# Layer 3's delta rule in 32 by 32 blocks, a pack of weights one place earlier in the load queue, and one expert's scaling on another engine

## The chip, the cores and the metric

The kernel runs on the eight cores of one Trainium2 chip. Each core takes 8 of the 64 batch rows through the whole network, with its own copy of the weights' traffic; the cores don't exchange anything. The metric is the device time of the slowest core in microseconds. A core has a TensorE for matrix products, VectorE, ScalarE and GpSimd for elementwise work, SyncE for issuing loads, SBUF for working data and eight PSUM banks for the results of products.

## The reference, cut to what matters

A tower of four layers over 128 rows per core (8 batch rows times 16 tokens) of 128 numbers. A masked token projection of 5000 inputs makes the rows; then each layer adds an attention part and an expert part, each on normalized rows. Two parts matter here. The experts of the first layer (eight of them, the two best weighed in) normalize each expert's result:

```python
for e in range(E):
    h = jax.nn.relu(xf @ w1[e] + b1[e]) @ w2[e] + b2[e]
    y = _layernorm(xf + h, gamma[e], beta[e])
    w = jnp.sum(jnp.where(idx == e, gates, 0.0), axis=-1)
    out = out + w[:, None] * y
```

The attention part of the last layer is a delta rule over 16 tokens, with 8 heads of 64:

```python
def step(mem, inp):
    q_t, k_t, vh_t, e_t, a_t = inp
    y_t = jnp.einsum('bhvk,bhk->bhv', mem, q_t)
    kn = k_t / jnp.maximum(jnp.linalg.norm(k_t, axis=-1, keepdims=True), 1e-12)
    err = jnp.einsum('bhvk,bhk->bhv', mem, kn) - vh_t
    ...
    decay = a4 * eye - e4 * (kn[:, :, :, None] * kn[:, :, None, :])
    mem = jnp.einsum('bhvk,bhkl->bhvl', mem, decay) - e4 * (err[:, :, :, None] * kn[:, :, None, :])
    return (mem, y_t)
```

## The kernel before

All engines run one program each, in an order written out by hand; they wait for each other on named signals (`done("name", n)`).

**Loads.** SyncE issues all loads on one queue. `tok_sp` (lines 230 to 256) streams the token weights, then `natf`, pack 1 (1180 KB, with the first layer's vectors), the weights of experts 0 to 5 (`expert_load`, 512 KB each) and pack 2 (1005.5 KB, with what layer 1's attention needs). When the token stage has freed its buffers, expert 6 follows, then half of pack 3 (2387 KB), then expert 7, whose buffer is free when expert 0 is done, and so on.

**Who waits for pack 2.** On TensorE, `a1_prep_pe` stands between the first layer's attention and the first expert part: three small products of layer 1's weights, 6 passes since a float32 product is two passes, then 8 passes that only keep the engine at work, then the transpose of the normalized rows and the router's product (`ln_pe`, `f0_pe`). Whatever holds `a1_prep_pe` holds these. GpSimd's `a1_prep_pool` waits for pack 2 as well.

**First expert part.** `f0_pe` runs the up and down products of eight experts, 16 passes each. VectorE (`f0_dve`) adds bias and row (`zb`), takes the statistics, and GpSimd (`f0_scale_pool`) makes two steps for each expert: subtract the mean and multiply by the gate (line 927), multiply by gamma (line 928). ScalarE makes the reciprocal root. VectorE's `weigh` (line 891) multiplies by that and adds to `hN`. In the loop over experts it weighs expert x - 2 for x from 2 to 5, then expert 4 too; experts 5, 6 and 7 come behind the loop. Then the next norm starts (line 314), and with it layer 1.

**Delta rule.** In `a3_pe`, `a3_act` and `a3_dve` the rule is solved in blocks. Rows and columns belong to (batch row, token), so what links the tokens of one batch row is 16 by 16 and everything else is zero. The kernel keeps the heads' matrices as two blocks of 64 by 64 on the diagonal, 4 batch rows each: a matrix of 4 heads is a tile of 128x256, and x = 1 and 0 are the two halves of the heads. `by_heads` makes the products of keys with keys (`a3_g`) and of queries with keys (`a3_gq`). `turn` and `turn_back` transpose blocks by a product with the identity, `square` squares the matrix and applies it to the state in the same product (moving side of 64 + 64 columns), `fourth` applies the fourth power to the query side, and the last products (`a3_y`) apply that to the state. Between these, ScalarE copies banks to SBUF (`a3_n`, `a3_mw`, `a3_pw`; and `a3_yT`, 128x512, at the end) and VectorE updates the state (`state`) and the query side (`fourth_add`). TensorE runs the chains of x = 1 and x = 0 in turn. The output product is made in bank 6; the last expert part starts on it.

Of the kernel before, what the change touches and what calls it, by code (L numbers as in the profile page):

```python
# [15 lines left out]
D = 128  # L16
# [18 lines left out]
def pack_columns():  # L35
# [113 lines left out]
def build(nc, a, out):  # L149

    ctx = ExitStack()
    with ctx:
# [78 lines left out]
        def tok_sp(sp):  # L231
# [85 lines left out]
        def ln_dve(dve, o, c, between=None):  # L317
# [4 lines left out]
            if c == 7:  # L322
                dve.wait_ge(*done("a3_o"))
                h = bank(6, 0, 128)
# [513 lines left out]

        xb = big(11264, 8 * D).rearrange("p (e d) -> p e d", d=D)
# [41 lines left out]
        def f0_dve(dve, o):  # L881
# [15 lines left out]
            for x in range(8):  # L897
# [6 lines left out]
                o.tell(V.bn_aggr(st[:, 6:8], st[:, 0:6]), "f0_var")  # L904
# [18 lines left out]
        def f0_scale_pool(pool, o):  # L923
            for x in range(8):
                pool.wait_ge(*done("f0_var", x + 1))
                pool.wait_ge(*done("gates", 1))
# [707 lines left out]
        full = [big(1280, 256), big(1536, 256)]  # L1634
        mt, pt, mw = ([big(6400 + 512 * x + 256 * y, 256) for y in range(2)] for x in range(3))
        nu3 = [big(9472 + 512 * x, 512).rearrange("p (b c) -> p b c", b=4) for x in range(2)]
        y_ps = PS[:, 512:5 * 512].rearrange("p (k c) -> p k c", k=2)[:, :, 0:256].rearrange("p k (b c) -> p k b c", b=4)
# [4 lines left out]
        def nu_all(x):  # L1642

            return h4(bank(2 * x))
# [27 lines left out]
        def same4():  # L1672

            return W("same4").unsqueeze(1).unsqueeze(3).to_broadcast([128, 4, 4, T])

        def dec4(x):

            return dec.rearrange("p (g x) t -> p x g t", x=2)[:, x].unsqueeze(2).to_broadcast([128, 4, 4, T])
# [4 lines left out]
        def a3_pe(pe, o):  # L1683
# [43 lines left out]
            def turn_halves(to, left):  # L1727

                for b in range(4):
                    for h in range(2):  # L1730
                        r = slice(64 * h, 64 * h + 64)
                        last = mm(PS[r, to * 512 + b * 64:to * 512 + (b + 1) * 64], left[r, b], W("ident")[r, r], tile_position=(64 * h, 64 * h))
                return last

            def turn(x):

                pe.wait_ge(*done(f"a3_m{x}"))
                o.tell(turn_halves(5 + x, h4(mt[x])), f"a3_tr{x}")

            def square(x, lv):  # L1740
# [5 lines left out]
                o.tell(halves(2 * x, h4(mw[x] if lv else mt[x]), nu3[x], 128), f"a3_lv{x}")  # L1746

            def turn_back(x):

                pe.wait_ge(*done(f"a3_n{x}", 2))  # L1750
                o.tell(turn_halves(5 + x, nu3[x][:, :, 0:64]), f"a3_tr{x}")

            def fourth(x, right):

                o.tell(halves(5 + x, nu3[x][:, :, 0:64], h4(right[x])), f"a3_p4{x}")
# [25 lines left out]
            for x in (1, 0):  # L1781
                pe.wait_ge(*done(f"a3_u{x}", 3))
                pe.wait_ge(*done(f"a3_pp{x}", 2))
                for b in range(4):
                    for h in range(2):
                        r = slice(64 * h, 64 * h + 64)
# [489 lines left out]
```

## Time and profile before

| | us |
|---|---|
| runs | 345.34, 343.55, 345.24 |
| median | 345.24 |
| profiled execution | 345.31 |
| its span, slowest core (core 1) | 343.5 |
| spans of the eight cores | 336.1 to 343.5 |

Busy on core 1: TensorE 293.2 us (85% of the span), VectorE 213.1 (62%), ScalarE 143.9 (42%), GpSimd 30.1 (9%). The queue of the loads moves 76.20 MB. The token stage fills about the first 140 us and is ruled by loads; behind it the layers follow one behind the other, each a chain through the engines with expert parts full of products. Busy shares of whole spans say little here: each stage has its own limit. The granted clock is that of TensorE, as a share of 2.4 GHz; 0.50 is 1.2 GHz. A row of the timeline merges neighbouring instructions of one kind: start, time from the first's start to the last's end, engine, line, what is written and read, how many. Times of products are modelled at their ends and overlap.

### The profile page before, as it was taken

Reading aid. Unit: us, or ns where it says so; the run is one execution under the profiler, and the core shown is the slowest. Engines: PE = TensorE matmul, PEld = TensorE weight load, DVE = VectorE, ACT = ScalarE, POOL = GpSimd, SP = SyncE. Lnnn points to the kernel's source line nnn. Section 1 sums busy time; section 2 is a strip of 40 time slices with the busy share of each in tenths; the row PEclk is TensorE's granted clock in tenths of the full one; section 3 lists DMA queues with packets and bytes.
Section 4 is the critical chain, followed back from the end, with each engine's and each line's share of the span. In section 5 each row is a group of like instructions: output and inputs, shape, how many; then the busy total and the mean of one; then the engine's idle time right before and its main releaser. Section 6 shows DMA issues by size and latency. Waiting matters only on the chain.

```text
span 343.5 us, 8026 instructions; the slowest of 8 cores (336.1 to 343.5 us)
## 1 busy us (share of the span) xinstructions
PE 293.2 (85%) x3293; PEld 239.5 (70%) x3293; DVE 213.1 (62%) x458; ACT 143.9 (42%) x417; POOL 30.1 (9%) x57
## 2 busy tenths in 40 slices
PE   0326479998999899895998999999999999999997
PEld 0214258666757665654998889748898986889996
DVE  0446678977888897741455975497388868336122
ACT  2000001620341153250573654692568837548563
POOL 2000000000000000003064013164000000000000
PEclk9999999999999999997699999999999999999999
DMA  7999999999999999999174008990004850004870
GB/s 169 334 335 342 333 344 332 350 310 336 332 345 343 339 340 328 296 334 326 40 220 138 3 23 289 326 383 33 2 0 144 259 213 0 4 2 147 282 248 8
DMA packets 16167, 76.72 MB, mean 223 GB/s; under 512 B 1793, under 2 KB 2433, under 8 KB 15490
## 3 DMA queue, kind: packets, MB, share of 16 engines
q1 hardware_dynamic: 16130, 76.20, 66.8%
q8 instruction: 26, 0.43, 0.5%
q14 instruction: 11, 0.09, 0.1%
HBM read 76.13 MB, written 0.07 MB: 222 GB/s over the span
## 4 chain that ended last, share of the span: by engine, by line
PE 54%; DMA 25%; DVE 12%; SPq 3%; ACT 3%; issue 2%; POOL 1%; DVEq 0%; ACTq 0%; POOLq 0%
PE banks L182 53%; DMA big<-tok_w 19%; DMA weights<-pack 6%; DVE big L266 4%; SPq L229 3%; DVE big L1452 1%; PE banks L351 0%; POOL zt L927 0%; DVE big L1434 0%; ACT big L1855 0%; DVE stat L314 0%; DVE xT L334 0%; ACT hid L796 0%; ACT big L803 0%; DVE weights L568 0%
## 5 line engine op out<-in xcount | busy, mean ns | idle before, releaser
L266 DVE TENSOR_TENSOR big<-big,weights 128x1536 f32<-128x1536 f32 (+1 forms) x54 | 90.9, 1698 | 39.3 <-DMA big<-tok_w 38.4
L182 PE MATMUL banks<-weights 128*128 128x128 f32 (+4 forms) x632 | 88.3, 344 | 3.7 <-DMA weights<-pack 3.4
L182 PE MATMUL banks<-big,side 128*32 128x128 f32 x1248 | 53.6, 316 | 35.4 <-DVE big L266 35.1
L182 PEld LDWEIGHTS banks<-weights 128*128 128x128 f32 (+2 forms) x632 | 64.5, 180 | 26.5 <-issue 20.7
L182 PEld LDWEIGHTS banks<-big,side 128*32 128x32 f32 x1248 | 36.8, 125 | 47.4 <-DVE big L266 29.6
L310 ACT ACTIVATE stat<-stat,eps 128x1 f32<-128x1 f32 x11 | 3.3, 296 | 85.8 <-DVE stat L315 85.8
L182 PE MATMUL banks<-wslot,hid 128*128 128x128 f32 x280 | 36.9, 276 | 0.5 <-DVE zN L835 0.5
L182 PEld LDWEIGHTS banks<-wslot,hid 128*128 128x128 f32 x280 | 34.1, 193 | 0.9 <-ACT big L807 0.6
L182 PE MATMUL banks<-xT,wslot 128*128 128x128 f32 x240 | 34.0, 291 | 0.1
L182 PEld LDWEIGHTS banks<-xT,wslot 128*128 128x128 f32 x240 | 31.4, 206 | 0.5 <-DVE hid L821 0.3
L803 ACT ACTIVATE hid<-banks,weights 128x128 f32<-128x128 f32 x72 | 20.4, 372 | 8.1 <-PE banks L182 8.1
L835 DVE SCALAR_TENSOR_TENSOR hN<-banks,gate,hN 128x128 f32<-128x128 f32 x27 | 9.5, 351 | 22.3 <-PE banks L182 22.0
L539 ACT ACTIVATE weights<-banks 128x1024 f32<-128x1024 f32 x14 | 13.9, 1024 | 16.2 <-PE banks L182 16.2
L182 PE MATMUL banks<-big 64*64 64x64 f32 (+4 forms) x278 | 18.5, 256 | 1.1 <-DVE big L1446 0.4
L182 PEld LDWEIGHTS banks<-big 64*64 64x64 f32 (+2 forms) x278 | 12.8, 138 | 5.6 <-issue 2.6
L920 POOL TENSOR_TENSOR big<-weights,xN 128x1024 f32<-128x1024 f32 x1 | 2.3, 2337 | 154.2 <-DVE xN L329 154.2
L796 ACT ACTIVATE hid<-banks,weights 128x128 f32<-128x128 f32 x32 | 9.2, 371 | 11.1 <-PE banks L182 11.1
L182 PE MATMUL banks<-big,weights 128*128 128x128 f32 (+5 forms) x100 | 13.0, 300 | 0.4 <-ACT big L539 0.2
L803 ACT ACTIVATE big<-banks,weights 128x128 f32<-128x128 f32 x40 | 11.4, 367 | 3.1 <-PE banks L182 3.1
L182 PEld LDWEIGHTS banks<-big,weights 128*128 128x128 f32 (+5 forms) x100 | 10.4, 169 | 3.0 <-issue 1.7
L826 DVE SCALAR_TENSOR_TENSOR hid<-banks,nb,big 128x128 f32<-128x128 f32 x40 | 11.3, 344 | 1.3 <-ACT big L807 1.0
L182 PE MATMUL banks<-weights,big 64*64 64x64 f32 (+6 forms) x104 | 11.1, 267 | 0.8 <-ACT big L1845 0.4
(380 smaller groups left out, 353.1 us busy)
## 6 DMA issues: line engine op xcount, KB each, us to landing
big<-tok_w SPq DMA_DIRECT2D x51, 768.0 KB, 15.4
wslot<-ffn SPq DMA_DIRECT2D x31, 512.0 KB, 5.0
wslot<-ffn SPq DMA_DIRECT2D x8, 384.0 KB, 3.9
side<-ffn SPq DMA_DIRECT2D x5, 512.0 KB, 5.6
weights<-pack SPq DMA_DIRECT2D x1, 2387.5 KB, 15.3
weights<-pack SPq DMA_DIRECT2D x1, 2387.0 KB, 24.1
weights<-pack SPq DMA_DIRECT2D x1, 2052.5 KB, 19.4
weights<-tok_m SPq DMA_DIRECT2D x1, 1728.0 KB, 16.2
```

The lines of the kernel that those rows point to most:

```text
L182: return nc.tensor.matmul(o, l, r, start=start, stop=stop, skip_group_check=True, **kw)
L229: sp.dma_start(dst, src).then_inc(S[name], 16)
L266: o.tell(V.tensor_tensor(w, w, m.unsqueeze(2).to_broadcast([128, n, ET, D]), ALU.mult), "tok_masked")
L310: o.step(A.activation(dst, var, ACT.Ln, bias=eps[:, 0:1]))
L539: o.tell(A.activation(ex_of(g, cc), PS[:, b0 * 512:(b0 + 2) * 512], ACT.Exp), "a0_exp")
L796: last = A.activation(hid_slot(x)[:, f * 128:(f + 1) * 128], up(x, f), ACT.Relu, bias=W("f0_b1", 4 * e + f, 4 * e + f + 1))
L803: last = A.activation(dst[:, f * 128:(f + 1) * 128], up(x, f), func, bias=W(name, 4 * e + f, 4 * e + f + 1), scale=-1.0 if k == 2 else 1.0)
L826: last = V.scalar_tensor_tensor(out=hid_slot(x)[:, at], in0=up(x, f), scalar=nb2[:, 4 * e + f:4 * e + f + 1], in1=exp_slot(x)[:, at], op0= ...
L835: o.tell_step(V.scalar_tensor_tensor(out=sink, in0=result(x), scalar=g[:, e:e + 1], in1=sink, op0=ALU.mult, op1=ALU.add), "ffn_sum")
L920: o.tell(Q.tensor_tensor(xb[:, :, :], W("f0_b2").rearrange("p (e d) -> p e d", d=D), xN[:, :].unsqueeze(1).to_broadcast([128, 8, D]), ALU. ...
L1452: o.tell(V.tensor_tensor_scan(quarter(dA[c], q), quarter(dA[c], q), bank(4 + q), 0.0, ALU.mult, ALU.add), "a2_scan")
```

## The change

Three edits.

1. In the load queue pack 2 goes directly behind pack 1, ahead of experts 0 to 5.
2. First expert part, expert 7 (`OWN`): GpSimd multiplies expert 7's gamma by its gate once, when the gates are there, and no longer scales expert 7. VectorE makes the scaled term itself from mean and that product. Expert 4's weighing moves from inside the loop to behind it, behind expert 7's statistics.
3. Delta rule: the matrices are kept as four blocks of 32 by 32 (2 batch rows each), so a matrix of 4 heads is 128x128. `halves` becomes `pairs`, with tile positions (32h, 32h) for h from 0 to 3: a turn or a fourth power has 32 passes of 32 columns where it had 16 of 64; a square has 32 passes of 96 columns (32 of the matrix, 64 of the state) where it had 16 of 128. `by_heads` has 64 passes of 32 columns on tiles at (64x, 32h) where it had 32 of 64. The last products go to banks 1, 3, 4 and 6, and their copy is split: ScalarE takes banks 1 and 3, VectorE banks 4 and 6 (`a3_yT2`). The output product therefore moves from bank 6 to bank 0, the passes that keep TensorE at work in the last norm to bank 2, and the second expert of the last part waits for the copy of h out of bank 0, a wait that stood ahead of the third down product before.

```diff
             load(sp, WP[1][:, :], a["pack1"], "pack1")
+            load(sp, WP[2][:, :], a["pack2"], "pack2")
             for x in range(WSLOTS - 1):
                 expert_load(sp, x)
-            load(sp, WP[2][:, :], a["pack2"], "pack2")
...
             def weigh(x, before):
                 dve.wait_ge(*done("f0_rstd", x + 1))
-                dve.wait_ge(*done("f0_scaled", x + 1))
+                if x < OWN:
+                    dve.wait_ge(*done("f0_scaled", x + 1))
...
-                o.tell(V.bn_aggr(st[:, 6:8], st[:, 0:6]), "f0_var")
+                if x < OWN:
+                    o.tell(V.bn_aggr(st[:, 6:8], st[:, 0:6]), "f0_var")
+                else:
+                    o.tell_step(V.bn_aggr(st[:, 6:8], st[:, 0:6]), "f0_var")
+                    dve.wait_ge(*done("f0_gammag"))
+                    own = o.begin(V.scalar_tensor_tensor(out=zt[:, x % 4], in0=z, scalar=st[:, 6:7], in1=W("f0_gamma", x * D, (x + 1) * D),
+                                                         op0=ALU.subtract, op1=ALU.mult))
...
-                if x == 5:
-                    added = weigh(4, added)
-            for x in range(5, 8):
+            for x in range(4, 8):
+                if x == OWN:
+                    o.end(own)
                 added = weigh(x, added)
...
         def f0_scale_pool(pool, o):
-            for x in range(8):
+            pool.wait_ge(*done("gates", 1))
+            for x in range(OWN, 8):
+                w = W("f0_gamma", x * D, (x + 1) * D)
+                last = Q.tensor_scalar(w, w, gate[:, x:x + 1], None, ALU.mult)
+            o.tell(last, "f0_gammag")
+            for x in range(OWN):
...
-        def halves(to, left, right, n=64):
+        def pairs(to, left, right, n=32):
             for b in range(4):
-                for h in range(2):
-                    r = slice(64 * h, 64 * h + 64)
-                    last = mm(PS[r, to * 512 + b * n:to * 512 + (b + 1) * n], left[r, b], right[r, b], tile_position=(64 * h, 64 * h))
+                for h in range(4):
+                    r = slice(32 * h, 32 * h + 32)
+                    last = mm(PS[r, to * 512 + b * n:to * 512 + (b + 1) * n], left[r, b], right[r, b], tile_position=(32 * h, 32 * h))
...
                 for b in range(4):
-                    for h in range(2):
-                        c = slice(64 * h, 64 * h + 64)
+                    for h in range(4):
+                        c = slice(32 * h, 32 * h + 32)
                         for x in range(2):
                             r = slice(64 * x, 64 * x + 64)
-                            last = mm(PS[c, to[x] * 512 + b * 64:to[x] * 512 + (b + 1) * 64], kT[r, b, c], right[r, b, c],
-                                      tile_position=(64 * x, 64 * h))
+                            last = mm(PS[c, to[x] * 512 + b * 32:to[x] * 512 + (b + 1) * 32], kT[r, b, c], right[r, b, c],
+                                      tile_position=(64 * x, 32 * h))
...
-                o.tell(halves(2 * x, h4(mw[x] if lv else mt[x]), nu3[x], 128), f"a3_lv{x}")
+                o.tell(pairs(2 * x, h4(mw[x] if lv else mt[x]), nu3[x], 96), f"a3_lv{x}")
...
-            o.tell(A.activation(yT3.rearrange("p b (k c) -> p k b c", k=2), y_ps, ACT.Copy), "a3_yT")
+            o.tell(A.activation(yT3.rearrange("p b (k c) -> p k b c", k=4)[:, 0:2], y_ps[0], ACT.Copy), "a3_yT")
...
+            dve.wait_ge(*done("a3_y", 2))
+            o.tell(V.tensor_copy(yT3.rearrange("p b (k c) -> p k b c", k=4)[:, 2:4], y_ps[1]), "a3_yT2")
...
-            for x in range(first, first + 2):
-                up_pe(pe, o, x)
+            up_pe(pe, o, first)
+            pe.wait_ge(*done("a3_hcopy"))
+            up_pe(pe, o, first + 1)
```

## Rows read from the trace of the kernel before

**Rows 1.** The view of the cores: span and mean granted TensorE clock.

```profile
core 0: 336.1 us, clock 0.985
core 1: 343.5 us, clock 0.985
core 2: 342.1 us, clock 0.985
```

**Rows 2.** The chain that ended last, core 1: start us, us, what.

```profile
136.55 22.19 DMA weights<-pack
```

**Rows 3.** Stretches of core 1: length, busy (instructions) by engine, PEclk, DMA share, GB/s.

```profile
155.40:158.80 3.40, 0.05 (x2) 0.02 (x1) 0.89 (x3) 0.78 (x3) 1.49 (x1) 0.95 1.03 346
158.80:162.20 3.40, 3.40 (x15) 3.15 (x15) 0.00 (x0) 0.00 (x0) 1.91 (x7) 0.50 0.95 332
162.20:168.00 5.80, 5.26 (x25) 5.13 (x25) 2.76 (x15) 2.12 (x9) 0.00 (x0) 0.50 0.15 63
168.00:170.00 2.00, 2.00 (x17) 2.00 (x17) 0.26 (x2) 1.41 (x6) 0.00 (x0) 0.83 0.00 0
170.00:186.00 16.00, 16.00 (x141) 15.59 (x139) 9.56 (x37) 9.70 (x39) 10.15 (x16) 1.00 0.67 207
```

**Rows 4.** Timeline of core 1: norms ahead of the first and the last expert part.

```profile
156.72 0.41 DVE L329 TENSOR_SCALAR xN<-banks,stat 128x128 f32<-128x128 f32 x1 [0.67 <-ACT stat L311]
...
162.90 0.57 PE L182 MATMUL banks<-weights,xT 128*128 128x8 f32 x2 [0.54 <-DVE xT L334]
...
184.96 0.29 DVE L314 BATCH_NORM_STATS2 stat<-hN 128x6 f32<-128x128 f32 x1
...
306.41 0.41 DVE L329 TENSOR_SCALAR xN<-banks,stat 128x128 f32<-128x128 f32 x1 [0.67 <-ACT stat L311]
...
307.66 0.40 PE L182 MATMUL banks<-weights,xT 128*128 128x16 f32 x2 [0.45 <-DVE xT L334]
```

**Rows 5.** Timeline of core 0: the first expert part.

```profile
155.60 0.41 DVE L329 TENSOR_SCALAR xN<-banks,stat 128x128 f32<-128x128 f32 x1 [0.67 <-ACT stat L311]
155.80 1.83 PE L182 MATMUL banks<-weights 128*128 128x32 f32 x14 [1.49 <-DMA weights<-pack]
...
158.28 0.36 PE L182 MATMUL banks<-weights,xT 128*128 128x8 f32 x2 [0.54 <-DVE xT L334]
...
162.34 9.98 SPq L229 DMA_DIRECT2D wslot<-ffn  x6
...
175.77 0.79 POOL L927 TENSOR_SCALAR zt<-zb,zst,gate 128x128 f32<-128x128 f32 x1
...
177.19 0.35 DVE L891 SCALAR_TENSOR_TENSOR hN<-zt,zst,hN 128x128 f32<-128x128 f32 x1 [0.84 <-POOL zt L928]
177.58 0.29 DVE L314 BATCH_NORM_STATS2 stat<-hN 128x6 f32<-128x128 f32 x1
```

**Rows 6.** DMA issues of core 1 from 130 to 165 us: KB each, median us to landing.

```profile
wslot<-ffn SPq DMA_DIRECT2D x6, 512.0 KB, 17.1
...
weights<-pack SPq DMA_DIRECT2D x1, 1005.5 KB, 22.2
```

**Rows 7.** Timeline of core 2: the same norm.

```profile
156.81 0.41 DVE L329 TENSOR_SCALAR xN<-banks,stat 128x128 f32<-128x128 f32 x1 [0.67 <-ACT stat L311]
```

**Rows 8.** Timeline of core 1 in layer 3's attention.

```profile
288.47 0.69 PE L182 MATMUL banks<-big 64*64 64x64 f32 x32
288.57 0.28 ACT L1822 ACTIVATE big<-banks 128x128 f32<-128x128 f32 x1
...
288.99 0.29 DVE L1914 TENSOR_TENSOR big<-big 128x128 f32<-128x128 f32 x1
...
292.23 0.68 PE L182 MATMUL banks<-weights,big 64*64 64x64 f32 x16
...
292.75 1.92 PE L182 MATMUL banks<-big 64*64 64x128 f32 x32
...
292.96 0.39 ACT L1841 ACTIVATE big<-banks 128x256 f32<-128x256 f32 x1 [0.81 <-PE banks L182]
...
299.02 0.42 DVE L1954 TENSOR_TENSOR big<-big,banks 128x256 f32<-128x256 f32 x1 [0.17 <-PE banks L182]
...
303.38 0.60 ACT L1868 ACTIVATE big<-banks 128x512 f32<-128x512 f32 x1 [2.07 <-PE banks L182]
```

More of the change, by code:

```diff
@@ L323, in ln_dve @@
                 dve.wait_ge(*done("a3_o"))
-                h = bank(6, 0, 128)
+                h = bank(0, 0, 128)
             moments(o, h, stat[:, 0:6], stat[:, 6:8], "ln_var")
@@ L1633, in build @@
         las, ec, fb, dec = (big(5376 + 128 * x, 128).rearrange("p (h t) -> p h t", t=T) for x in range(4))
[L1634 to L1637, printed above, removed]
+        full = [big(1280, 128), big(1536, 128)]
+        mt, pt, mw = ([big(6400 + 512 * x + 256 * y, 128) for y in range(2)] for x in range(3))
+        nu3 = [big(9472 + 512 * x, 384).rearrange("p (b c) -> p b c", b=4) for x in range(2)]
+        y_ps = [PS[:, at * 512:(at + 4) * 512].rearrange("p (k c) -> p k c", k=2)[:, :, 0:128].rearrange("p k (b c) -> p k b c", b=4)
+                for at in (1, 4)]
         yT3 = big(11520, 512).rearrange("p (g n) -> p g n", g=4)
@@ L1737, in turn @@
                 pe.wait_ge(*done(f"a3_m{x}"))
-                o.tell(turn_halves(5 + x, h4(mt[x])), f"a3_tr{x}")
+                o.tell(turn_pairs(5 + x, h4(mt[x])), f"a3_tr{x}")
             def square(x, lv):
@@ L1745, in square @@
                     pe.wait_ge(*done(f"a3_mw{x}"))
-                o.tell(halves(2 * x, h4(mw[x] if lv else mt[x]), nu3[x], 128), f"a3_lv{x}")
+                o.tell(pairs(2 * x, h4(mw[x] if lv else mt[x]), nu3[x], 96), f"a3_lv{x}")
             def turn_back(x):
                 pe.wait_ge(*done(f"a3_n{x}", 2))
-                o.tell(turn_halves(5 + x, nu3[x][:, :, 0:64]), f"a3_tr{x}")
+                o.tell(turn_pairs(5 + x, nu3[x][:, :, 0:32]), f"a3_tr{x}")
             def fourth(x, right):
-                o.tell(halves(5 + x, nu3[x][:, :, 0:64], h4(right[x])), f"a3_p4{x}")
+                o.tell(pairs(5 + x, nu3[x][:, :, 0:32], h4(right[x])), f"a3_p4{x}")
             turn(1)
@@ L1865, in a3_act @@
                 act.wait_ge(*done(f"a3_p4{x}", 2))
[L1866 removed]
+                o.tell(A.activation(mw[x], bank(5 + x, 0, 128), ACT.Copy), f"a3_pw{x}")
             act.wait_ge(*done("a3_y", 2))
[L1868 removed]
+            o.tell(A.activation(yT3.rearrange("p b (k c) -> p k b c", k=4)[:, 0:2], y_ps[0], ACT.Copy), "a3_yT")
         def a3_dve(dve, o):
@@ L1929, in a3_dve @@
             dve.wait_ge(*done("a3_g"))
-            o.tell(V.tensor_tensor(mt[1], full[1], bank(6, 0, 256), ALU.mult), "a3_m1")
+            o.tell(V.tensor_tensor(mt[1], full[1], bank(6, 0, 128), ALU.mult), "a3_m1")
             dve.wait_ge(*done("a3_mvq"))
@@ L1935, in a3_dve @@
             o.step(spread(0))
-            o.tell(V.tensor_tensor(mt[0], full[0], bank(5, 0, 256), ALU.mult), "a3_m0")
+            o.tell(V.tensor_tensor(mt[0], full[0], bank(5, 0, 128), ALU.mult), "a3_m0")
             dve.wait_ge(*done("a3_norm"))
@@ L1943, in query @@
                 dve.wait_ge(*done("a3_gq"))
-                o.tell_step(V.tensor_tensor(pt[x_], full[x_], bank((4, 7)[x_], 0, 256), ALU.mult), f"a3_p{x_}")
+                o.tell_step(V.tensor_tensor(pt[x_], full[x_], bank((4, 7)[x_], 0, 128), ALU.mult), f"a3_p{x_}")
             def state(x_, lv):
                 dve.wait_ge(*done(f"a3_n{x_}", lv + 2))
-                u = nu3[x_][:, :, 64:128]
-                o.tell(V.tensor_tensor(u, u, nu_all(x_)[:, :, 64:128], ALU.add if lv else ALU.subtract), f"a3_u{x_}")
+                u = nu3[x_][:, :, 32:96]
+                o.tell(V.tensor_tensor(u, u, nu_all(x_)[:, :, 32:96], ALU.add if lv else ALU.subtract), f"a3_u{x_}")
             def fourth_add(x_, n):
                 dve.wait_ge(*done(f"a3_p4{x_}", n))
-                o.tell(V.tensor_tensor(pt[x_], pt[x_], bank(5 + x_, 0, 256), ALU.add), f"a3_pp{x_}")
+                o.tell(V.tensor_tensor(pt[x_], pt[x_], bank(5 + x_, 0, 128), ALU.add), f"a3_pp{x_}")
             state(1, 0)
@@ L1980, in f3_pe @@
                     up_pe(pe, o, x + 2)
-                if x == first + 2:
-                    pe.wait_ge(*done("a3_hcopy"))
                 down_pe(pe, o, x)
@@ L1991, in f3_act @@
             act.wait_ge(*done("ln_x", 7))
-            o.tell(A.activation(hN[:, :], bank(6, 0, 128), ACT.Copy), "a3_hcopy")
+            o.tell(A.activation(hN[:, :], bank(0, 0, 128), ACT.Copy), "a3_hcopy")
             act.wait_ge(*done("g_shift", 4))
@@ L2080, in _ @@
             a3_pe(pe, o)
-            ln_pe(pe, o, 7, 8, bank(0, 0, 128))
+            ln_pe(pe, o, 7, 8, bank(2, 0, 128))
             f3_pe(pe, o)
```

40 lines of the change are left out of this document (20 added, 20 removed), and 2 rows, old and new, of the table l3.

## The prediction

> **What bounds the kernel now.** I read the view of the cores first. The time is that of the slowest core, and the eight differ by more than this change could easily give: core 0 ends at 336.1 us, core 1 at 343.5, core 2 at 342.1 [rows 1]. Then the chain that ended last on core 1: the one long transfer behind the token stage is that of pack 2, 22.19 us from its issue at 136.55, so it lands at 158.74 [rows 2]. Then the stretches around it: TensorE does 0.05 us of work in 155.4 to 158.8; its granted clock is 0.95 there, 0.50 until 168.0, 0.83 in the next 2 us, and 1.00 behind that [rows 3]. So it falls from 2.4 to 1.2 GHz right behind an idle stretch that the pack made, and comes back in the middle of the first expert layer. Last the instructions of the same place on core 1 and on core 0, where the wait was short. On core 1 the normalized rows (xN) start at 156.72, the router's product 6.18 later, the next norm (stat) 28.24 later [rows 4]. On core 0 the same distances are 2.68 and 21.98 us, with a pack wait of 1.49 [rows 5]. Behind the next norm both need the same time to the end of their spans: 158.5 us (336.1 - 177.58, and 343.5 - 184.96). The spread between the cores is made in this one place. That is where the pack's move acts; the expert edit acts at the end of that layer, and the delta rule in the 25 us of layer 3's attention.
>
> **Pack 2 sooner.** It goes ahead of six experts, 3.1 MB of the same queue, which moves 332 to 346 GB/s there [rows 3]. It therefore lands some 9.3 us sooner: at about 149.5 on core 1, 5 us before TensorE wants it. The 14 passes behind the wait (1.83 us at full clock on core 0 [rows 5]) then run under the norm, which is being computed anyway. What is late next is the norm itself: xN, transpose, copy, product. Where nothing else holds it, the product starts 1.25 us behind xN's start (306.41 to 307.66 [rows 4]). So on core 0 the 2.68 become 1.25: 1.43 less. On core 1 the 6.18 become 1.25: 4.93 less, and the half clock goes too, since TensorE no longer stands still there: core 1 needs 22.06 us from product to next norm, core 0 19.30, so 2.76 more. Together 7.7 us on core 1 [rows 4, 5].
> The six experts land later by the pack's 1.03 MB, about 3.2 us. They landed a median 17.1 us from issues that began at 133, near 151 [rows 6]; now near 154. The first is wanted at 158 and then one per 1.8 us or slower, so I cost this at nothing; that cover is some 4 us. The load of the eighth expert goes out 4.06 us behind the router's product (162.34 against 158.28 [rows 5]). On core 1 that is now at 162, when half of pack 3 still has the queue: it thins out only between 162.2 and 168.0, with 63 GB/s on average [rows 3]. Its products are the twelfth of sixteen groups in a stage of 19 us, near 169, so I cost it at nothing too; if that cover is gone it costs 1 to 2 us.
>
> **The last first-layer expert on VectorE.** Today GpSimd scales expert 6 and then expert 7 in turn. Its first step for the last one starts at 175.77, VectorE's last sum waits for it at 177.19 (0.84 us idle), the norm follows at 177.58 [rows 5]. With gate and gamma multiplied together beforehand, VectorE makes the last term in one step of about 0.35 (the row of the last sum), GpSimd ends with expert 6 at 175.77, and the sums of experts 6 and 7, about 0.39 each, have to follow. The sums of experts 4 and 5 move behind the last statistics, which moves those up by one sum (0.35) but leaves them to be done. Expert 6's sum can't start before 175.85, expert 7's is 0.39 later, the norm 0.39 behind that: 176.7 at the earliest, instead of 177.58, 0.8 to 0.9 less. I take 0.8, with 0.4 and 1.1 as ends. The added product of gamma is one GpSimd step of 0.79 behind the gates; GpSimd waits for the first statistics then, and has per expert about a third of its time free.
>
> **The delta rule in 32 by 32 blocks.** Elementwise: copies and products of 128x256 become 128x128. VectorE 0.42 to 0.29, ScalarE 0.39 to 0.28 [rows 8]. Seven of these stand one behind the other (first copy, two powers, three additions or copies between fourth powers, the last addition): 0.8 us. The last copy of 128x512 (0.60) is split over two engines, each about 0.4: 0.2. Together 1.0.
> Products: each turn and each fourth power goes from 16 passes of 64 columns on two array tiles (0.68) to 32 passes of 32 columns on four. No row has passes of 32 columns on tiles of that shape. The nearest is the group of 32 passes of 64 columns on four tiles: 0.69 for twice the passes of 0.68 [rows 8], so the pace there goes by columns per tile. Upper bound of the new group: 0.69, as in that row. Lower bound: its pass-to-pass part halved, (0.69 - 0.27)/2 + 0.2, about 0.4. I take 0.50, nearer the lower, since the row shows no limit by number yet. Seven such groups stand on the chain: 1.3 less (0 to 1.9). The squares go from 128 to 96 columns, 1.92 for the two becomes about 1.5: 0.4 less. The two groups by heads have 64 passes instead of 32; one hides behind the wait for v, the other is on the chain: 0.2 more (0 to 0.5). The groups now differ in tile shape from each other (32x32, 64x32, 32x64); no row prices such a switch alone, I take 0.3, with 0 and 0.6 as ends. And the two halves x = 1 and 0 alternate on TensorE, so where one gets faster the other's chain is last; I take off 0.4 for that. Sum: 1.0 + 1.3 + 0.4 - 0.2 - 0.3 - 0.4 = 1.8 us less; with the bounds 0.0 to 2.6.
> The result moves from bank 6 to bank 0, so the second expert of the last layer waits for the copy of h, which is done while the first one's products run: nothing.
> A rule that speaks against this part: the Trainium skill, TensorE: Matmul & The Clock Gate, section "Wait — 56ns, not 53.3ns?", says that matmuls never start closer than about 25 ns, however small. The trace disagrees: 32 passes in 0.69 us are at most 22 ns apiece, the last one's full length counted in [rows 8]. By that rule of the Trainium skill a group of 32 would take about 1.0 us, seven of them 2.2 more instead of 1.3 less, and this part would lose about 2 us.
>
> **The sum.** The slowest core is no longer the one with the longest pack wait but the one with the latest norm, core 2 with xN at 156.81 [rows 7] (core 1 156.72). From xN to the next norm: 21.98 - 1.43 - 0.8 = 19.75. From there 158.5 - 1.8. Span: 156.81 + 19.75 + 156.7 = 333.3 against 343.5. Outside the span lie 345.31 - 343.5 = 1.8 us. Predicted 335.1; the profiled execution's 345.31 is as good as the median of the runs, 345.24, so nothing is to be corrected.
>
> **The rivals.**
> (a) Small passes don't get cheaper: groups of 32 cost 0.69 or more, as by the upper bound. Layer 3 gains nothing and the time is 336.9. At worst the pace per pass stays that of today's two-tile groups, (0.68 - 0.27)/15 = 27 ns [rows 8]: a group of 32 then takes 1.1, seven of them 2.9 more, the by-heads group on the chain 0.9 more, and the time is about 339.3. For it: no row shows a pace below 64 columns. Against: on four tiles twice the passes took the same time. Chance 0.17. (The floor of the Trainium skill's TensorE: Matmul & The Clock Gate, cited above, would give this worst case.)
> (b) The clock still falls on some core, for another short idle stretch (token stage or layer 3, where the products now leave gaps). Price from core 1: 2.8 us for about 7 us at half clock in a stage full of products [rows 3, 4]: 338. For it: core 0 too has a mean clock of 0.985, without the pack wait's fall. Against: its falls cost nothing that can be seen in 336.1. Chance 0.13.
> (c) The move doesn't do what it says: the queue serves transfers side by side, pack 2 still lands last, and only the other two parts count: 345.3 - 2.6 = 342.7. Against: the pack, last in the queue, landed 5 us behind the issue-to-landing of the experts before it. Chance 0.03.
> (d) Slower than before: the short products of layer 3 let TensorE's activity sink, the clock falls there and stays low through the last expert layer, 36 us full of products. Each microsecond at half clock costs about half of one; to eat up the 10 us gained it has to last more than 20 us. Were it low from 300 to the end, 18 us are lost: 353. The trace has full clock all through layer 3 now, with waits in it. Chance 0.02.
>
> **How the numbers follow.** Forecast 335.1 at 0.65, (a) 0.17, (b) 0.13, (c) 0.03, (d) 0.02. The forecast's own bounds: layer 3 from -2.6 to 0 gives 334.3 to 336.9, the start of the norm differs by 2 us between cores and so between executions: 332.5 to 337. (a) at its worst and (b) reach 339. Range 332.5 to 339. A difference of 0.5% is about what a measurement of this kernel can tell from no change. Faster by over 0.5% (below 343.5): all but (d) and a part of nothing else, 0.96; same 0.02; slower 0.02.
>
> **What would show it.** In the profile after: no wait of TensorE for the pack; clock 1.00 from 155 to 180 on the cores; 1.25 us from xN to the router's product; no VectorE wait for GpSimd ahead of the second norm, and 19.7 us from xN to it; the groups of 32 passes at 0.5; from 288 us' counterpart to the last copy 1.8 us less in layer 3. Wrong would be the forecast if the spread between the cores stays at 7 us, if an expert's load is waited for, or if the 32-pass groups take 0.7 and more.

## The result: 347.2 us, slower than before, and the profile after

The changed kernel took 347.24 us (median), the kernel before 344.41 on the same chip in the same hour: ratio 1.0063, 95% interval 1.0037 to 1.009. Seven of the 20 runs of the changed kernel and one of the 20 before were in a slower state (359 to 361 us): they are in these medians, not in the ratio (without them 346.62 against 344.40). The forecast was 335.1, the range 332.5 to 339. In the profiled execution the slowest core is core 7 with 344.7 us; the mean granted clock of the cores lies between 0.940 and 0.990.

First the part in which the forecast held. VectorE's rows of core 7: the write of xN behind the token stage, the statistics of the next norm, those ahead of and behind layer 3's attention.

```profile
159.75 0.41 DVE L329 TENSOR_SCALAR xN<-banks,stat 128x128 f32<-128x128 f32 x1 [0.67 <-ACT stat L311]
179.59 0.29 DVE L314 BATCH_NORM_STATS2 stat<-hN 128x6 f32<-128x128 f32 x1
...
273.08 0.29 DVE L314 BATCH_NORM_STATS2 stat<-hN 128x6 f32<-128x128 f32 x1
...
305.74 0.30 DVE L314 BATCH_NORM_STATS2 stat<-banks 128x6 f32<-128x128 f32 x1 [2.23 <-PE banks L182]
```

From xN to the next norm it is 19.84 us, on all eight cores within 0.01; before it was 21.98 on core 0 and 28.24 on core 1 [rows 4, 5]. The wait for the pack, the fall of the clock behind it and VectorE's wait for GpSimd are gone. But layer 3's attention, norm to norm, takes 32.66 us here and 30.50 to 32.66 on the eight cores. In the kernel before it is 26.75 to 26.77 (rows of another run of it are shown with e9 below).

On core 7 a part of this comes ahead of anything that was changed. These are the first products of layer 3 that the third edit touches, by_heads, on core 7 and on core 5:

```profile
284.57 0.76 PE L182 MATMUL banks<-big 64*32 64x32 f32 x64
```

```profile
278.93 0.76 PE L182 MATMUL banks<-big 64*32 64x32 f32 x64
```

They start 11.49 us behind the norm on core 7 and 10.01 behind it (268.92) on core 5. Between them and the norm core 7 has a stretch of 3.4 us from 279.9 at a granted clock of 0.50, core 5 has none. So about 1.5 us of core 7's 32.66 are due to a fall of the clock ahead of the first changed product. No other core of this profile has one there, though core 7 of e6 does; its cause is open.

Where the rest of layer 3's time goes is seen on core 5 (30.50 us). Windows of TensorE: length, busy time and passes, granted clock.

```profile
282.00:286.00 4.00, 3.39 (x198) 1.00 0.01 4
286.00:290.00 4.00, 2.29 (x134) 1.00 0.02 4
290.00:294.00 4.00, 2.28 (x166) 1.00 0.01 4
294.00:297.00 3.00, 1.82 (x59) 0.50 0.03 5
297.00:300.00 3.00, 3.00 (x14) 0.50 0.00 0
```

TensorE is busy for a little over half of 286 to 294, and then the clock falls to the lower level (1.2 GHz). The waits of the same core, 280 to 308, say what it stood still for:

```profile
PEld banks L182 <- issue: 4.9, 5, 1.8
PE banks L182 <- issue: 4.0, 3, 1.6
```

"issue" is time in which no semaphore was waited for. In the kernel before, the weight loads have 0.7 us of it in this layer, the products none. TensorE's timeline in the same place (start, us, passes, idle time before):

```profile
284.92 0.45 PE L182 MATMUL banks<-weights,big 32*32 32x32 f32 x32 [0.61 <-ACT big L1859]
285.30 0.76 PE L182 MATMUL banks<-big 64*32 64x32 f32 x64
285.99 0.45 PE L182 MATMUL banks<-weights,big 32*32 32x32 f32 x32
286.26 0.38 PE L182 MATMUL banks<-big 32*32 32x96 f32 x8
288.24 1.65 PE L182 MATMUL banks<-big 32*32 32x96 f32 x88 [1.60 <-issue]
...
291.80 1.55 PE L182 MATMUL banks<-big 32*32 32x32 f32 x122 [1.12 <-issue]
...
295.18 1.53 PE L182 MATMUL banks<-big 32*64 32x32 f32 x58 [1.31 <-issue]
```

The groups themselves are as quick as forecast: 32 passes in 0.45 us, 64 in 0.76. But three times TensorE stands still in the middle of a group: behind the eighth of a square's 32 passes, inside a fourth power, inside the y products. Nothing of the data can be late there. The DMA view of core 5, 280 to 300 us in 40 slices of 0.5 us, has one queue only:

```profile
DMA  0001000000010000001000000100000010000000
...
q8 instruction: 5, 0.08, 1.6%
```

These are five fetches of 16 KB of instructions, the last four 7 slices (3.5 us) apart. They begin at 285.98, 289.50 and 292.98, and TensorE goes on at 288.24, 291.80 and 295.18: 2.3, 2.3 and 2.2 us behind each. On the eight cores the products stand still in this way for 2.7 to 4.0 us in all (3.5 on core 7), two or three times on each. The page of the whole program has 8663 instructions in place of 8026 and 28 of these packets in place of 26.

### The profile page after: what moved, and what is told of

Its sections match the earlier page's. It is cut to its first block, busy times and chain, and to the rows that moved or that the text cites. A ratio compares the mean times of both kernels' runs of the same rounds, so it can differ in the third digit from the quotient of the medians.

```text
span 344.7 us, 8663 instructions; the slowest of 8 cores (338.4 to 344.7 us)
## 1 busy us (share of the span) xinstructions
PE 289.3 (84%) x3613; PEld 236.0 (68%) x3613; DVE 213.1 (62%) x460; ACT 142.0 (41%) x417; POOL 29.4 (9%) x56
## 4 chain that ended last, share of the span: by engine, by line
PE 58%; DMA 22%; DVE 12%; issue 4%; ACT 3%; SPq 0%; DVEq 0%; ACTq 0%
PE banks L182 57%; DMA big<-tok_w 22%; DVE big L266 4%; DVE big L1464 1%; ACT big L539 1%; PE banks L351 0%; DVE stat L314 0%; DVE big L1446 0%; ACT big L1869 0%; SPq L229 0%; ACT stat L310 0%; DVE xT L334 0%; DVE xN L329 0%; ACT big L803 0%; DVE weights L567 0%
## 5 line engine op out<-in xcount | busy, mean ns | idle before, releaser
L182 PE MATMUL banks<-big,side 128*32 128x128 f32 x1248 | 52.9, 312 | 40.6 <-DVE big L266 39.4
L182 PE MATMUL banks<-weights 128*128 128x128 f32 (+4 forms) x632 | 86.1, 340 | 0.4 <-ACT weights L539 0.4
L182 PEld LDWEIGHTS banks<-weights 128*128 128x128 f32 (+2 forms) x632 | 62.9, 177 | 22.6 <-issue 20.3
L182 PE MATMUL banks<-xT,wslot 128*128 128x128 f32 x240 | 31.4, 277 | 0.1
L182 PEld LDWEIGHTS banks<-xT,wslot 128*128 128x128 f32 x240 | 28.9, 192 | 0.5 <-DVE hid L821 0.3
L803 ACT ACTIVATE hid<-banks,weights 128x128 f32<-128x128 f32 x72 | 20.3, 369 | 8.1 <-PE banks L182 8.1
L182 PE MATMUL banks<-big 32*32 32x32 f32 (+6 forms) x534 | 18.9, 248 | 4.7 <-issue 3.5
L182 PEld LDWEIGHTS banks<-big 32*32 32x32 f32 (+4 forms) x534 | 12.8, 132 | 9.7 <-issue 6.9
L182 PE MATMUL banks<-big,weights 128*128 128x128 f32 (+5 forms) x100 | 13.2, 303 | 0.4 <-ACT big L539 0.2
L182 PE MATMUL banks<-weights,big 32*32 32x32 f32 (+6 forms) x168 | 12.1, 242 | 0.8 <-ACT big L1859 0.6
L182 PEld LDWEIGHTS banks<-weights,big 32*32 32x32 f32 (+3 forms) x168 | 8.3, 136 | 4.0 <-ACT big L1859 0.8
```

The costliest lines, as they stand in the source:

```text
L182: return nc.tensor.matmul(o, l, r, start=start, stop=stop, skip_group_check=True, **kw)
L803: last = A.activation(dst[:, f * 128:(f + 1) * 128], up(x, f), func, bias=W(name, 4 * e + f, 4 * e + f + 1), scale=-1.0 if k == 2 else 1.0)
```

## The experiments

e5, e6, e7 and e12 have one run each; the others have 5 to 11 and a ratio with its interval. Unless said otherwise the ratio is to the kernel before on the same chip. "Layer 3" is the distance between the norms ahead of and behind its attention, "first expert part" that from xN to the next norm.

**e1_old_delta: the first two edits alone.** Against the changed kernel, two of the places where the third edit is taken back:

```diff
-        full = [big(1280, 128), big(1536, 128)]
+        full = [big(1280, 256), big(1536, 256)]
...
-        def pairs(to, left, right, n=32):
+        def halves(to, left, right, n=64):
```

> The changed kernel without its third edit: pack 2 sooner and the last expert on VectorE, with the delta rule in the old blocks of 64 by 64. Theory A (the first two edits gain what was forecast, and the delta rule loses all of it and more in layer 3): 8 us less than before, about 336 to 337 us, ratio 0.975 to 0.98; layer 3's attention from norm to norm 26.8 us as before; full clock from 155 us to the end. Rival B (the first two edits gain on some cores only and the token stage gives it back): 340 us or more, ratio above 0.985.

342.74 against 345.76 us, ratio 0.990 (0.9867 to 0.9934). Layer 3 is 26.76 on every core and the first expert part 19.84. So the loss is the third edit's, but the other two bring 3.0 us, about 40% of what was forecast, and the 336 to 337 us expected here were missed; e9 and e11 ask why.

**e2_delta_only: the third edit alone** (pack 2 behind the experts, the last expert on GpSimd, as before).

> The kernel before with the third edit alone: 32 by 32 blocks, split copy, bank moves. Theory A: layer 3's attention takes 30.5 to 32.7 us from norm to norm where it took 26.8, with gaps of 1.3 to 1.9 us on TensorE within groups of products and a clock that falls behind them; the clock falls behind the pack wait too, as before. So 4 to 6 us more than before, about 349 us, ratio 1.012 to 1.02. Rival B (the loss in layer 3 needs the earlier stages to be faster, so it isn't there alone): ratio below 1.0.

350.87 us, ratio 1.0168 (1.0116 to 1.0221), 5.1 us slower. Layer 3 is 30.5 to 31.2, and core 0 again has TensorE waiting for "issue":

```profile
PEld banks L182 <- issue: 4.3, 5, 1.9
PE banks L182 <- issue: 3.3, 2, 1.7
```

**e3_pack_only: the pack's move alone.** One line of the kernel before is moved.

```diff
+            load(sp, WP[2][:, :], a["pack2"], "pack2")
             for x in range(WSLOTS - 1):
                 expert_load(sp, x)
-            load(sp, WP[2][:, :], a["pack2"], "pack2")
```

> Pack 2 ahead of the six experts alone. Theory A: the wait and the fall of the clock behind it go on every core, 7.7 us less on the core that was slowest: 337 to 338 us, ratio 0.977 to 0.983; 20.55 us from the first norm's xN to the next norm. Rival B (the clock falls elsewhere in the first expert part): 340 us or more.

342.23 us, ratio 0.9919 (0.9884 to 0.9954): not the 337 to 338 expected, though no core has a fall of the clock in the first expert part. Core 0:

```profile
156.33 0.41 DVE L329 TENSOR_SCALAR xN<-banks,stat 128x128 f32<-128x128 f32 x1 [0.67 <-ACT stat L311]
176.95 0.29 DVE L314 BATCH_NORM_STATS2 stat<-hN 128x6 f32<-128x128 f32 x1
```

20.62 here, 20.63 or 20.64 on the others: the 1.43 forecast for core 0 is 1.36, and the spread in this part is gone. In the time, though, the move brings less than half of the 7.7 us; see e9.

**e4_own_only: the second edit alone.**

```diff
+        OWN = 7
...
-                dve.wait_ge(*done("f0_scaled", x + 1))
+                if x < OWN:
+                    dve.wait_ge(*done("f0_scaled", x + 1))
```

> The last expert's scaling on VectorE alone. Theory A: 0.8 us less at the end of the first expert part, pack wait and clock fall as before: about 343.5 us, ratio 0.996 to 0.999. Rival B (GpSimd's added product delays the first scaled expert and gives it back): ratio 1.0 or more.

344.09 us, ratio 0.996 (0.9934 to 0.9986). The first expert part is 20.4 to 25.0 with the pack wait in it. With e3 and e1 the edit is worth 20.63 - 19.84 = 0.79 us: the forecast's 0.8.

**e5_half_blocks: the changed kernel with half of the block products** (b = 2 and 3 are left out at all four places where the blocks are made, so its output isn't the reference's; one of the places is shown). The blocks and the elementwise steps are the changed kernel's, the number of instructions (8023) is again that of before (8026).

```diff
-            for b in range(4):
+            for b in range(2):
```

> The changed kernel with only two of the four heads of each half in the delta rule's block products (turns, squares, fourth powers, by heads, last products): 32x32 tiles and 32 columns as in the change, but half as many passes, as many as in the old blocks. The other half of these products is left out. Theory F (TensorE's instructions can't be brought in as fast as 32-column passes use them up): no gap of over 1 us inside the groups, the clock stays full in layer 3, and its attention takes at most 24 us from norm to norm. Theory S (small tiles or little work per pass let the clock fall, or stall the array): the clock falls as in the changed kernel or more, since there is less work still; gaps of over 1 us stay.

339.76 us. Layer 3 is 22.76 on five cores, up to 24.2 where the clock fell. Core 0 in layer 3, waits and DMA from 280 to 300:

```profile
PEld banks L182 <- issue: 1.0, 5, 0.3
```

```profile
DMA  0000000000000000010000000001000000100000
...
q8 instruction: 3, 0.05, 1.1%
```

On no core does a product wait for "issue", or a load for more than 0.3 us. Small blocks in the old number of passes don't stop TensorE.

**e6_shift: the changed kernel with 128 additional TensorE instructions** long before layer 3, in the token stage, so that the fetches fall elsewhere in it.

```diff
+                if u == 16:
+                    keep_warm(32, bank(0, 0, 128))
```

> The changed kernel with 32 more products that only keep TensorE at work, in the token stage, which waits for loads: 128 more instructions ahead of layer 3, nothing else moved. Theory F: the fetches of 16 KB fall at other products of layer 3, half a block earlier in the program, and the gaps with them; each gap still ends 2.2 to 2.3 us behind the start of a fetch. Theory S (a cause at certain products, as a change of tile shape or a bank): gaps at the same products as in the changed kernel. Time within 1.5 us of the changed kernel by either.

348.55 us, layer 3 29.3 to 31.6. TensorE of core 5, whose norm ahead of layer 3 starts at 276.20:

```profile
293.50 0.33 PE L182 MATMUL banks<-big 64*32 64x32 f32 x24 [0.37 <-issue]
...
297.40 0.69 PE L182 MATMUL banks<-big 32*32 32x32 f32 x57 [1.77 <-issue]
...
300.95 2.33 PE L182 MATMUL banks<-big 32*32 32x32 f32 x109 [1.55 <-issue]
```

The standstills end 17.3, 21.2 and 24.8 us behind that norm; in the changed kernel's core 5 they ended 19.3, 22.9 and 26.3 behind its own (268.92). They went to other products, by_heads and two groups of 32x32, because of instructions that run 130 us before. No product, buffer or semaphore of layer 3 was touched. They end 2.3 to 2.8 us behind a fetch. Theories F and S part here: the standstills moved with the fetches and didn't stay at their products.

**e7_gq_six_times: e1 with the query's by_heads product made six times**, 160 passes more on the old 64x64 tiles.

```diff
-            by_heads((4, 7), qT, "a3_gq")
+            for n in range(6):
+                by_heads((4, 7), qT, "a3_gq" if n == 5 else None)
```

> The old 64 by 64 blocks with the first two edits, and the query products by heads made six times over instead of once (same result): 160 passes of 64 columns on four tiles of 64x64 more, each group 0.46 us, so 2.3 us by columns. Theory F: these use up 640 instructions in less time than two fetches take, so gaps of about 1 us or more appear here too, ending 2.2 to 2.3 us behind the start of a fetch, and the six groups together take 5 us or more. Theory S (only 32-column tiles do this): no gap, 2.3 us more than with one group, full clock.

344.44 us. Layer 3 is 29.5 to 30.0, 2.8 to 3.3 more than in e1. Core 5:

```profile
287.81 2.97 PE L182 MATMUL banks<-big 64*64 64x64 f32 x190
290.61 0.63 PE L182 MATMUL banks<-weights,big 64*64 64x64 f32 x16
291.08 0.61 PE L182 MATMUL banks<-big 64*64 64x128 f32 x8
292.23 0.98 PE L182 MATMUL banks<-big 64*64 64x128 f32 x14 [0.55 <-issue]
```

At the pace of the first row (190 passes in 2.97, some 15 ns each) the 160 passes are 2.3 to 2.5 us. The standstill came in the group of squares behind them, but with 0.55 us of idle (0.23 to 0.71 on the eight cores, ending 2.2 to 2.6 us behind a fetch) it is smaller than theory F expected, and the six groups took nothing like 5 us; theory S expected none. I take it that one burst uses up what was fetched ahead, and that the slower passes behind it let the fetches catch up; that is argued, not shown. The clock didn't fall in this layer.

**e8_split_copy: e1 with the last copy split over ScalarE and VectorE**, as in the change (VectorE's half is shown).

```diff
+            o.tell(V.tensor_copy(yT3.rearrange("p b (k c) -> p k b c", k=2)[:, 1], y_ps[:, 1]), "a3_yT2")
```

> First two edits, old blocks, and of the third edit only the split of the last copy over ScalarE and VectorE. Theory: 0.2 us less than with the first two edits alone, 336 to 337 us, ratio to before 0.975 to 0.98. If the added wait of TensorE on a second engine costs more than the shorter copy gives, the time is equal to that of the first two edits or above.

343.53 us, ratio 0.9919 (0.9877 to 0.9961). Layer 3 is 26.63 to 26.66 in place of 26.76: the split is worth 0.1 us, not 0.2, and can't be told from e1 in the time (the 336 to 337 expected were again those of the forecast).

**e9_before_again, e10_after_again, e11_old_delta_again: the kernels before, after and e1 on one chip**, each with a profile. No edit beyond theirs.

> The kernel before, unchanged, with a profile of its own on the chip that also runs the next kernels. Its ratio against itself shows what the comparison can tell: 1.000 within 0.004. Open question: e1_old_delta gained half of what was forecast, and its trace has half-clock stretches at 203 and 310 us (expert parts of layers 1 and 3) that the first trace of before lacks. Theory S (these belong to the chip or the hour, not to the edits): they are in this profile of before too, second norm to sixth 94.1 to 95.1 us where the first trace had 93.47, last norm to the end 39.3 to 40.8 where it had 38.25. Theory C (the edits cause them: the cores now run their expert parts closer together, since the waits that spread them are gone): none here at 203 or 310, 93.5 and 38.3. A little for S: e4_own_only keeps the pack wait and shows them.

> The changed kernel, unchanged, on the same chip as e9. Layer 3's attention 30.5 to 32.7 us again on all cores, with the clock at half in it, and three standstills of 1.3 us and more inside groups of block products that end 2.2 to 2.3 us after a fetch of 16384 bytes of instructions began. Under S its later expert parts have the same falls as before's here (94.1 to 95.1, 39.3 to 40.8), and the ratio is 1.00 to 1.012. Under C it is the edits that bring them whenever they come.

> The first two edits with the old 64 by 64 blocks (the kernel of e1_old_delta) once more, beside a profile of before from the same chip. Ratio 0.987 to 0.993 again. First expert part from xN to the next norm 19.84 us on every core, layer 3's attention 26.76. What is asked is the difference core by core to e9: under S the rest (second norm to sixth, last norm to the end) is that of e9 within 0.3 us, and what is missing from the forecast gain of 8.3 us lies in the token stage (xN later than e9's) and in that before's slowest core isn't always the one with the longest wait; under C the rest is 1.5 to 4 us longer than e9's.

The kernel before against itself: 1.0007 (0.9977 to 1.0036). After: 1.0052 (1.0016 to 1.0088), layer 3 30.7 to 31.6, with the clock at 0.50 for 6.8 to 13.7 us of it; its products stand still two or three times on each core, 2.6 to 4.5 us in all, each time until 2.2 to 2.8 us behind a fetch. e11: 0.9921 (0.9891 to 0.995), layer 3 26.74 to 26.76. Core 0 of e9 and of e11, windows of TensorE (clock behind the passes):

```profile
167.00:175.00 8.00, 8.00 (x70) 1.00 0.67 204
175.00:183.00 8.00, 7.00 (x57) 1.00 0.33 123
204.00:212.00 8.00, 7.98 (x59) 0.85 0.95 327
...
318.00:326.00 8.00, 8.00 (x60) 0.81 0.77 257
```

```profile
167.00:175.00 8.00, 8.00 (x59) 0.82 0.72 201
175.00:183.00 8.00, 7.55 (x54) 0.83 0.34 103
204.00:212.00 8.00, 8.00 (x58) 0.82 0.98 305
212.00:220.00 8.00, 7.83 (x40) 0.69 1.03 337
```

The stretches at 0.81 near 205 and 315 are in the unchanged kernel too, on this chip. 0.81 is neither of the two levels 0.50 and 1.00, and it doesn't look like a mean of them: the granted clock of e9's core 0 is 0.81 in each of 206 to 207, 207 to 209, 209 to 213 and 213 to 217, with TensorE busy throughout. They weren't in the first profiles of before and after, taken at another time. So they go with the chip or the hour, as theory S has it. But e11's cores 0 and 1, and e10's 2 and 3, have one more from 166 or 167 on, within 0.2 us of each other in each pair; e9 has none there. It costs 1.2 to 1.5 us in the first expert part (21.07 in place of 19.84) and e11's core 0 has 1.6 more up to the sixth norm. e1, e5, e6, e7, e8 and e12 don't have it, so whether the edits bring it is open.

The rest of the missing gain is in e9's rows of cores 1 and 4:

```profile
155.31 0.41 DVE L329 TENSOR_SCALAR xN<-banks,stat 128x128 f32<-128x128 f32 x1 [0.67 <-ACT stat L311]
181.69 0.29 DVE L314 BATCH_NORM_STATS2 stat<-hN 128x6 f32<-128x128 f32 x1
...
277.08 0.29 DVE L314 BATCH_NORM_STATS2 stat<-hN 128x6 f32<-128x128 f32 x1
...
303.84 0.30 DVE L314 BATCH_NORM_STATS2 stat<-banks 128x6 f32<-128x128 f32 x1 [2.71 <-PE banks L182]
```

```profile
159.53 0.41 DVE L329 TENSOR_SCALAR xN<-banks,stat 128x128 f32<-128x128 f32 x1 [0.67 <-ACT stat L311]
180.16 0.29 DVE L314 BATCH_NORM_STATS2 stat<-hN 128x6 f32<-128x128 f32 x1
```

Core 1 comes early to the norm and needs 26.38 us for the first expert part. Core 4 comes 4.2 us later and needs 20.63, no wait at all: the pack lands in time for it. Being late and waiting exclude each other. So, as I read it, the move takes the wait from the early cores, and the late core then sets the end: here 181.69 against 159.53 + 19.84 = 179.37, 2.3 us and not 7.7. As means over the eight cores the first expert part goes from 22.60 (e9) to 20.15 (e11), and the spans from 340.9 to 338.5.

**e12_old_tiny: e1 with small additional products ahead of each group.**

```diff
+        def tiny(k=16):
+            for i in range(k):
+                r = slice(32 * (i % 4), 32 * (i % 4) + 32)
+                mm(PS[r, 3 * 512 + 500 + i // 4:3 * 512 + 501 + i // 4], W("ident")[r, 0:32], W("ident")[r, 0:1], tile_position=(32 * (i % 4), 32 * (i % 4)))
```

> The first two edits with the old 64 by 64 blocks, and ahead of every group of block products as many additional products on 32 by 32 tiles as the change adds to that group (16, and 32 ahead of by_heads), of one column each, into columns that nobody reads; so layer 3 has the changed kernel's number of TensorE instructions with the old kernel's blocks. Theory F (instructions are fetched too slowly): standstills of over 1 us within layer 3's attention that end 2.2 to 2.3 us after a fetch began, and 30 to 32.5 us for it. Rival (the 32 by 32 blocks and their tile changes are what is slow): 288 more passes at 8.5 ns add 2.4 us at most, 26.8 to 29.2 us, and no standstill over 0.85 us.

I had counted wrongly: each product is two passes, so this adds 576 passes (3869 against e11's 3293), where the change adds 320. The numbers expected for the layer don't apply; the standstills do. 360.05 us, layer 3 37.6 to 42.8, with one to three standstills of the products on each core, the longest of each 0.8 to 1.7 us. Core 5:

```profile
289.32 0.36 PE L182 MATMUL banks<-weights 32*32 32x1 f32 x24
291.14 0.28 PE L182 MATMUL banks<-weights 32*32 32x1 f32 x8 [1.46 <-issue]
```

```profile
290.00:300.00 10.00, 8.86 (x212) 7.89 (x213) 1.17 (x3) 1.15 (x3) 0.00 (x0) 0.55 0.01 3
300.00:308.00 8.00, 8.00 (x229) 7.47 (x226) 1.59 (x4) 0.77 (x2) 0.00 (x0) 0.50 0.02 4
```

With the old blocks, too, TensorE stands still inside a group and goes on 2.4 us behind a fetch (288.77). So instructions that do next to no work bring the standstills, as theory F has it. But the additional products are themselves on 32x32 tiles, so e12 alone doesn't rule out that passes on small tiles stall TensorE. That rests on e5, where such blocks in half the number bring no standstill, on e6, where the standstills left their products for others, and on e7, where 64x64 tiles stand still too, if briefly. Nor do 576 passes at the rival's 8.5 ns, 4.9 us, explain the 10.8 to 16.0 us more. The second fence (busy times of all engines, the clock third from the end) shows that the clock stayed at the lower level for 8 us more in which TensorE was busy all the time with such small passes.

## Why the prediction was wrong, point by point

**The sum of the slowest core.** Forecast 156.81 + 19.75 + 156.7 = 333.3. Measured on core 7: 159.75 + 19.84 + 93.49 + 32.66 + 39.0 = 344.7. The difference of 11.4 is 2.9 in xN, 0.1 in the first expert part, 7.7 in layer 3 (24.95 was forecast) and 0.7 behind the last norm. Of the 7.7, about 1.5 lie ahead of the first changed product, 3.5 are standstills of the products, and the other 2.7 go with 8.7 us at the lower clock.

**The step that failed** is the delta rule's: "I take 0.50, nearer the lower, since the row shows no limit by number yet. Seven such groups stand on the chain: 1.3 less", and with it the sum of 1.8 less with bounds of 0 and 2.6. The size of a single group was right: 0.45 measured. Pass to pass it is (0.45 - 0.19)/31 = 8.4 ns, with 0.19 as the length of one. The elementwise terms were right too: ScalarE's copies went to 0.29, VectorE's products to 0.29, the two halves of the last copy to 0.38 and 0.42. What failed is the step from one group to seven: that the time of a group by itself can be multiplied. No term held that each pass needs two instructions, a load and a product, and that these have to be fetched. The first groups of 32 run at full pace; several of them behind each other outrun the fetches. In place of 1.8 us less, layer 3 took 3.7 to 5.9 us more (30.50 to 32.66 against 26.75). The counts were there to be read: the change adds 320 passes, 640 instructions. On core 5 the products stand still for 4.0 us in this layer by the trace, against none before. What is left above 24.95 once the standstills are taken off grows with the time at the lower clock inside the layer: 1.5 us with 5.4 us of it (core 5), 3.3 with 13.2 (core 6), and on all eight cores 0.25 to 0.33 for each microsecond (on core 7 without the fall ahead of the first changed product). So without standstills and falls the forecast's 24.95 would be about right; no run has the changed layer without them.

**The fetches' pace.** The Trainium skill, Runtime: NRT & Kernel Launch, section "Instruction fetch mechanics", says that an engine's instructions come in blocks of 16 KiB, 256 instructions each, and that crossing a block's boundary is "mostly hidden". The size agrees with the 16 KB packets here; that it is hidden doesn't hold for this stretch. Worked out from the rows with that page's 256: 3.5 us per block are 13.7 ns per instruction or 27 ns per pass, as an estimate. The 256 agree with the trace: between the fetches at 281.57 and 306.57, five blocks, core 5 has 1277 loads and products, 255 for each. The old turns and fourth powers run at (0.68 - 0.27)/15 = 27 ns per pass [rows 8], just at that estimate. From 100 us on, no two of these fetches are closer than 4.5 us in the trace of before, and none closer than 3.2 us in those of after, e10 and e12, on any core.

**Rival (a)**, that small passes don't get cheaper, isn't what happened: its mechanism is refuted by the 0.45 (and so is the floor of 25 ns of the Trainium skill's TensorE: Matmul & The Clock Gate, section "Wait — 56ns, not 53.3ns?"; 32 passes in 0.45 are at most 14 ns each). Its worst price, 27 ns per pass, is by chance the fetches' pace. As a sustained rate it would have been the right number, and at 339.3 still too low, since the standstills come in lumps on the chain and the clock falls too.

**Rival (d)**, the fall of the clock in layer 3, came true in kind at a chance of 0.02: every core of after falls to 0.50 in this layer, for 6.8 to 13.7 us of which up to 2.6 lie behind its end, and no core of e1 or e9. It was over by 308 us and didn't stay low through the last expert part. What I had as its cause, short products, and the standstills weren't told apart by after. e5 has short products and no standstill, and a fall on three of eight cores; e7 has a standstill of half a microsecond and no fall. So both seem to have a part; that is argued, not shown.

**The pack and the last expert.** 19.84 measured, 19.75 forecast, and the terms within this part came as forecast: 1.36 for 1.43, 0.79 for 0.8, no fall behind the norm in after or e1. Rival (c) is out. The experts moved behind the pack were not missed. But what this is worth in the kernel's time was over-estimated, 0.8 to 1.0% (e1, e11) in place of the 2.4% that 336.9 would be: I took the profiled execution's longest wait, 28.24 us, for the typical case, and the latest norm, 156.81, for a fixed one. The latest xN of the eight cores lies between 156.8 and 159.5 us in the profiles with the old order of the queue (before, e2, e4, e9), and between 157.1 and 161.0 in those of after, e1, e3, e5, e7, e8, e10 and e11. The range's "2 us between cores" left this out on the upper side. Whether the pack's new place itself makes xN later is open: its mean over the cores is 155.9 to 156.9 in the four with the old order and 156.1 to 157.3 in the eight with the new one, and core 7 of after, the latest, has a standstill of 1.23 us until 143.83 in the token stage, 2.5 us behind a fetch, where no other core of after has one over 0.6.

**The version to keep** is e1 or e3: ratio 0.990 and 0.992, faster than both kernels.

## What to carry to other kernels

Before a tile is cut into smaller ones, count the instructions per microsecond and not only the columns: where TensorE's passes are shorter than what a block of instructions takes to fetch (here 27 ns per pass by the estimate above, over several groups), the group gets faster and the stage slower. In a profile look for "issue" in the waits of an engine and for the spacing of the packets of its instruction queue, and move some instructions elsewhere to see whether the standstills move with the fetches. And where eight cores wait for one landing at a fixed time, early cores wait and late ones don't: a removed wait is worth the distance to the latest core, not the longest wait.

## What the runs showed of the hardware that I had not expected

- TensorE can outrun its instruction queue: standstills of the products of up to 2.1 us (e6, core 3) in a group of passes without any wait for data; those of 0.5 us and more in layer 3 are over 2.2 to 2.9 us behind the start of a 16 KB fetch.
- 32 passes on four tiles of 32x32 take 0.45 us, at 8.4 ns from pass to pass, where 32 passes of 64 columns on four tiles of 64x64 take 0.69 [rows 8].
- 128 instructions added 130 us earlier moved the standstills of layer 3 to other products, some 2 us sooner.
- The unchanged kernel (e9), and the other kernels behind the first pair, have a granted clock of 0.81 from near 205 us on and again in the last expert part on most cores, in stages full of products, within 0.3 us of each other on pairs of neighbouring cores and for up to 15 us; in the first pair of profiles neither kernel had this. So a profile of before from one chip or hour isn't the baseline for an experiment at another.
